# First attention of a decoder kernel: score products from two float32r parts, two heads per matmul pair, instead of three bf16 parts and one head

## The chip, the cores and the metric

The kernel runs on the 8 cores of one Trainium2 chip. Each core takes 8 of the 64 batches and runs the same program on its own data; the cores exchange nothing. The metric is the device time in microseconds of the slowest core.

## The reference, cut to what matters

Four residual blocks follow each other: a cross attention, a ternary feed-forward, a causal cross attention, and a workspace block. Only the first is changed:

```python
# x, ctx: (64, 128, 512); 128 channels, 8 heads of 16 channels, 512 positions
def _L0_xattn_ref(q, k, v):              # q = _layernorm(x, axis=-1), k = v = ctx
    qh = q.reshape(b * h, d // h, m)      # h = 8
    kh = k.reshape(b * h, d // h, -1)
    vh = v.reshape(b * h, c // h, -1)
    qk = jnp.einsum('bdm,bdn->bmn', qh, kh) * scale
    sm = jax.nn.softmax(qk, axis=-1)
    return jnp.einsum('bmn,bcn->bcm', sm, vh).reshape(b, c, m)
x = x + _L0_xattn_ref(_layernorm(x, axis=-1), ctx_2048, ctx_2048)
```

So each head multiplies a 16 x 512 query block with a 16 x 512 key block into 512 x 512 scores, in float32 accuracy.

## The kernel before, in words

**Parts.** The contraction over 16 channels is far shorter than the 128 rows of TensorE. A float32 value is split into three bf16 parts, and six of the nine part products are kept. POOL makes the parts (`q_split`, `k_split`, four instructions each per batch: round, rest, round, rest; the first batch's query by DVE), and DMAs copy them into `Q[i]` and `K[i]` ([98 rows, 8 heads, 512], bf16) at 16 rows per copy: six copies of 128 KB for the query, six for the key. Rows 96 and 97 of `K` are ones, and the same rows of `Q` hold the negated row maximum in two parts.

**Steps.** A group is 4 of a batch's 8 heads; the core has 16 groups, and step s works on several at once. All programs are written as a loop over steps (-8 to 17), each engine with its own order; semaphores join them.

- Maxima (group s+2): `Q` x `K` over 96 rows with a query tile as the stationary operand, two 512-column matmuls into two banks (L589), 8 such pairs per step; DVE reduces each pair to negated maxima (L485, 8 per step). Two pairs of banks alternate.
- Turn (group s+1): DVE splits the maxima in two parts (L489, L491), TensorE transposes them (L579), ScalarE copies them (L632), and ScalarE's DMA queue writes them into `Q` rows 96 and 97 (L644, two DMAs).
- Scores (group s): 16 matmuls over 98 rows (L566), one bank each from a ring of three, and 16 exponentials on ScalarE into `P` (L615). The step's first score matmul waits for the DMAs of L644.
- Values (group s-1): four times per step, 4 heads x 512 columns of float32 `P` times `V` in the four 32-column tiles (L599, two records per float32 matmul). ScalarE copies the sums out (L620) and stores them (L624).

TensorE's order inside a step, for k in 0 to 15: score k; at odd k a maxima pair; at k = 3 the turn before that pair; at k = 3, 7, 11, 15 the values.

**Beside it.** SyncE issues the loads of x, ctx and ctxT (L340 to L342), the copies of the parts (L354, L356; the first query's are on ScalarE's queue, L650) and weight loads (L332). DVE also does the layernorm moments of a coming batch every second step (L497, L500) and a sum over weights in steps 0 to 7 (L524). In steps 9 to 12 ScalarE rounds weights (L639) twice per step. The feed-forward of the first batches is interleaved into steps 14 and 15; the other blocks follow.

Of the kernel before, what the change touches and what calls it, by code (L numbers as in the profile page):

```python
# [16 lines left out]
F32 = mybir.dt.float32  # L17
BF16 = mybir.dt.bfloat16
# [176 lines left out]
def attention0(nc, st, banks, x, ctx, ctxT, ident, heads_out, ffn, x_res):  # L195
# [12 lines left out]
    KROW = 6 * D  # L208
    KALL = KROW + 2
    EPS = 1e-5  # L210
# [15 lines left out]
    spared["splits"] = nc.sbuf_base, 2 * NB * 3 * M * 2  # L226
# [4 lines left out]
    var_eps = sb("var_eps", [128, 1], F32)  # L231
# [3 lines left out]
    Q = [sb(f"Q{i}", [KALL, H, M], BF16) for i in range(NB)]  # L235
    spared["last_Q"] = nc.sbuf_base - H * M * 2, H * M * 2
    K = [sb(f"K{i}", [KALL, H, M], BF16) for i in range(NB)]
# [6 lines left out]
    max_parts = sb("max_parts", [128, 2, 2 * G * NT], BF16)  # L244
    max_rows = sb("max_rows", [2 * G * NT, 2, 128], BF16)
# [3 lines left out]
    w_ones, w_sums, w_total = sb("w_ones", [128, 128], F32), sb("w_sums", [128, 2, 4], F32), sb("w_total", [128, 2], F32)  # L249
# [13 lines left out]
    first_chain, first_ones = sem("first_chain"), sem("first_ones")  # L263
# [25 lines left out]
    def by_channel(t):  # L289
        return t.rearrange("(h d) m -> d h m", d=D)  # L290
# [14 lines left out]
    def turned(s):  # L305
        return ring(s, TURN)[0:2 * SCORES, 0:64].bitcast(BF16)
# [21 lines left out]
    def _(sp):  # L328
# [5 lines left out]
        def load_rows(s):  # L334
            if s.half(8) == 0 and s.exists(8):
# [4 lines left out]
                sp.dma_start(x_in[i][:, :], by_channel(x[b])).then_inc(x_loaded[i], 16)  # L340
                sp.dma_start(c_in[i][:, :], by_channel(ctx[b])).then_inc(c_loaded[i], 16)
                sp.dma_start(cT_in[i][:, :].rearrange("p (t c) -> p t c", t=NT), ctxT[b].rearrange("(t p) c -> p t c", p=128)).then_inc(cT_loaded[i], 16)  # L342

        def transfer_parts(s):
            if s.half(4) == 0 and s.exists(4):
                b, i = s.batch(4), s.slot(4)
                if s.k != -4:
                    sp.wait_ge(q_split_done, b + 1)
                sp.wait_ge(k_split_done, b + 1)
                at_least(sp, scores_filled, (b - (NB - 1)) * (2 * SCORES))  # L350

                if s.k != -4:
                    for n, part in enumerate((0, 0, 1, 1, 0, 2)):
                        sp.dma_start(Q[i][n * D:(n + 1) * D, :, :], q_split[:, i, part, :]).then_inc(Q_loaded[i], 16)  # L354
                for n, part in enumerate((0, 1, 0, 1, 2, 0)):
                    sp.dma_start(K[i][n * D:(n + 1) * D, :, :], k_split[:, i, part, :]).then_inc(K_loaded[i], 16)  # L356

# [45 lines left out]
    def _(pool):  # L403
        pool.memset(neg_half[:, :], -0.5).then_inc(preset, 1)
        pool.wait_ge(preset, 1)
        pool.memset(V[0][:, :, :, D:2 * D], 1.0).then_inc(preset, 1)
        pool.wait_ge(preset, 2)
        LINKS = 9
# [7 lines left out]
        def step(s):  # L416
            if s.half(6) == 0 and s.exists(6):
# [10 lines left out]
                if s.k == -6:  # L428
                    pool.sem_inc(pool_chain, 4)
            if s.half(6) == 0 and s.exists(6) and s.k != -6:  # L430
                b, i = s.batch(6), s.slot(6)
                link(3, pool.tensor_scalar(z[:, :], x_in[i][:, :], mean_var[:, i, 0:1], rstd[:, :], ALU.subtract, ALU.mult))
                at_least(pool, Q_loaded[i], s.lap(6) * 96)
                q = q_split[:, i]
                link(4, pool.tensor_scalar(q[:, 0, :], z[:, :], 1.0, 0.0, ALU.mult, ALU.add))
                link(5, pool.tensor_tensor(rest[:, 0, :], z[:, :], q[:, 0, :], ALU.subtract))
                link(6, pool.tensor_scalar(q[:, 1, :], rest[:, 0, :], 1.0, 0.0, ALU.mult, ALU.add))
                pool.tensor_tensor(q[:, 2, :], rest[:, 0, :], q[:, 1, :], ALU.subtract).then_inc(q_split_done, 1)
                pool.wait_ge(q_split_done, b + 1)
            if s.half(5) == 0 and s.exists(5):  # L440
# [5 lines left out]
                pool.wait_ge(c_loaded[i], s.lap(5) * 16 + 16)  # L446
                at_least(pool, K_loaded[i], s.lap(5) * 96)
                k = k_split[:, i]
                link(7, pool.tensor_scalar(k[:, 0, :], c_in[i][:, :], 1.0, 0.0, ALU.mult, ALU.add))
                link(8, pool.tensor_tensor(rest[:, 1, :], c_in[i][:, :], k[:, 0, :], ALU.subtract))  # L450
                link(9, pool.tensor_scalar(k[:, 1, :], rest[:, 1, :], 1.0, 0.0, ALU.mult, ALU.add))
                pool.tensor_tensor(k[:, 2, :], rest[:, 1, :], k[:, 1, :], ALU.subtract).then_inc(k_split_done, 1)
                pool.wait_ge(k_split_done, b + 1)
            if s.k == -3:
                for i in range(1, NB):
                    pool.memset(K[i][KROW:KALL, :, :], 1.0).then_inc(preset, 1)
                    pool.wait_ge(preset, 1 + 2 * i)
                    pool.memset(V[i][:, :, :, D:2 * D], 1.0).then_inc(preset, 1)
                    pool.wait_ge(preset, 2 + 2 * i)
# [4 lines left out]
            if s.k == SCALES:  # L464
                pool.memset(w_half[:, :], 0.5).then_inc(preset, 1)
                pool.wait_ge(preset, 1 + 2 * NB)
# [12 lines left out]
    def _(dve):  # L479
        def step(s):  # L480
            if s.exists(2):
                g, p = s.group(2), s.half(2)
                for u in range(2 * G):
                    dve.wait_ge(max_filled, g * (2 * G) + (u + 1))
                    dve.tensor_reduce(neg_max[:, p, 2 * u:2 * u + 2], max_ps[u % 2][:, :, :], AX.X, ALU.max,  # L485
# [3 lines left out]
                dve.tensor_copy(max_parts[:, p, 0:G * NT], neg_max[:, p, :]).then_inc(max_hi_done, 1)  # L489
                dve.wait_ge(max_hi_done, g + 1)  # L490
                dve.tensor_tensor(max_parts[:, p, G * NT:2 * G * NT], neg_max[:, p, :], max_parts[:, p, 0:G * NT],  # L491
                                  ALU.subtract).then_inc(max_parts_done, 1)
                dve.wait_ge(max_parts_done, g + 1)
            if s.half(7) == 0 and s.exists(7):
                b, i = s.batch(7), s.slot(7)
                dve.wait_ge(x_loaded[i], s.lap(7) * 16 + 16)
# [5 lines left out]
            if s.k == -7:  # L502
# [4 lines left out]
                dve.tensor_copy(q[:, 0, :], z[:, :]).then_inc(first_chain, 1)  # L507
                dve.wait_ge(first_chain, 2)
                dve.tensor_tensor(rest[:, 0, :], z[:, :], q[:, 0, :], ALU.subtract).then_inc(first_chain, 1)
                dve.wait_ge(first_chain, 3)  # L510
                dve.tensor_copy(q[:, 1, :], rest[:, 0, :]).then_inc(first_chain, 1)
                dve.wait_ge(first_chain, 4)
# [1754 lines left out]
```

## Time and profile before

| | |
|---|---|
| median of 3 runs | 625.96 us (624.71 to 628.21) |
| profiled execution, its slowest core (core 1) | span 628.5 us; the other cores 614.5 to 625.0 us |
| first maxima matmul to first turn | 25.1 to 37.1 us |
| turns of groups 0 to 15 | 37.1 to 236.9 us; group 1 at 48.0, group 9 at 158.0 |
| scores of the last group begin | 247.6 us |
| rest (feed-forward, second attention, workspace block) | to 628.5 us |

The times of a view are microseconds from the start of the span of that core. A group of instructions gives its busy time as a union (overlapping records count once) and the mean of one record; for TensorE a record goes on until its modelled end, so the start of the next one says when the array was free. "Idle before" is time in which the engine did nothing ahead of these instructions, with what ended the wait. PEclk is the granted TensorE clock as a share of 2.4 GHz.

### The profile page before, as it was taken

To read this page: it belongs to the slowest core of one execution; us is meant where nothing else is said; L and a number is where in the kernel's file an instruction comes from. 1 tells how busy PE (TensorE), PEld (TensorE's weight loads), DVE (VectorE), ACT (ScalarE), POOL (GpSimd) and SP (SyncE) were. 2 spreads that over 40 slices of the span, in tenths; PEclk is the share of its full clock that TensorE was granted. 3 is DMA by queue.
4 is the path that set the end of the run, shared out by engine and by line. 5 is a ranking of instruction groups with operands and counts; after the bars stand their busy time and mean duration, and the time that the engine had idled before them with its cause. 6 is when DMAs were issued, how large, how long until landed. Compare 5 with 4: busy or idle time off the path is not lost. (4 is left out here: it accounts for less than half of the span.)

```text
span 628.5 us, 9523 instructions; the slowest of 8 cores (614.5 to 628.5 us)
## 1 busy us (share of the span) xinstructions
PE 517.9 (82%) x3204; PEld 239.8 (38%) x3204; DVE 410.0 (65%) x661; ACT 337.4 (54%) x826; POOL 237.2 (38%) x310
## 2 busy tenths in 40 slices
PE   0386999988998997878987489998699898999982
PEld 0012222222222222268765245554436446354450
DVE  5597699888788883057877367788524734535535
ACT  0004577766678878557775088888212525444331
POOL 5976063361331146649411246362400211202404
PEclk9999799999899999788999799999799999999997
DMA  8999287968839424230000167440000000000101
GB/s 171 143 222 157 36 160 160 174 147 124 145 64 215 132 71 139 69 99 24 1 2 2 30 196 197 138 116 1 1 1 1 1 1 1 0 1 2 67 1 67
DMA packets 44400, 51.52 MB, mean 82 GB/s; under 512 B 8064, under 2 KB 29056, under 8 KB 44352
## 3 DMA queue, kind: packets, MB, share of 16 engines
q1 hardware_dynamic: 40160, 45.80, 35.1%
q10 hardware_dynamic: 4192, 5.12, 3.0%
q8 instruction: 26, 0.43, 0.3%
q14 instruction: 22, 0.18, 0.1%
HBM read 31.76 MB, written 6.42 MB: 61 GB/s over the span
## 5 line engine op out<-in xcount | busy, mean ns | idle before, releaser
L485 DVE TENSOR_REDUCE a_neg_max<-banks 128x2 f32<-128x1024 f32 x128 | 150.1, 1217 | 36.5 <-PE banks L589 36.4
L615 ACT ACTIVATE a_P<-banks 128x512 f32<-128x512 f32 x256 | 135.5, 609 | 68.0 <-PE banks L566 64.7
L589 PE MATMUL banks<-a_K,a_Q 96*128 96x512 bf16 x256 | 87.7, 429 | 28.5 <-DMA a_Q<-a_q_split 25.1
L566 PE MATMUL banks<-a_Q,a_K 98*128 98x512 bf16 x256 | 84.2, 404 | 14.6 <-DMA a_Q<-a_max_rows 9.9
L599 PE MATMUL banks<-a_P,a_V 128*32 128x512 f32 x512 | 72.5, 639 | 2.0 <-ACT a_out_sb L620 2.0
L566 PEld LDWEIGHTS banks<-a_Q,a_K 98*128 98x128 bf16 x256 | 21.7, 100 | 98.7 <-ACT a_P L615 58.4
L1527 ACT ACTIVATE c_P<-c_s_ps,c_bias 128x128 f32<-128x128 f32 x128 | 45.6, 374 | 5.1 <-DVE c_bias L1376 5.1
L589 PEld LDWEIGHTS banks<-a_K,a_Q 96*128 96x128 bf16 x256 | 22.9, 103 | 64.6 <-DMA a_Q<-a_q_split 25.1
L1371 DVE TENSOR_REDUCE c_s_ps<-c_s_ps 128x4 f32<-128x512 f32 x32 | 22.3, 696 | 16.2 <-PE c_s_ps L1449 16.1
L1447 PE MATMUL c_s_ps<-c_KD,c_qT 64*128 64x256 f32 x128 | 23.5, 444 | 5.9 <-ACT c_P L1527 4.7
L424 POOL TENSOR_SCALAR a_var_eps<-a_mean_var 128x1 f32<-128x1 f32 x8 | 1.5, 190 | 69.6 <-DVE a_mean_var L500 69.5
L1527 ACT ACTIVATION_READ_ACCUMULATOR c_P<-c_s_ps,c_bias 128x1 f32 x128 | 27.2, 213 | 0.0
L599 PEld LDWEIGHTS banks<-a_P,a_V 128*32 128x32 f32 x512 | 10.3, 110 | 29.2 <-issue 23.2
L1915 DVE COPY d_A<-d_F 128x512 f32<-128x512 f32 x16 | 11.1, 691 | 14.4 <-PE d_F L1966 14.4
L1806 DVE TENSOR_TENSOR d_y<-d_xb_ps,d_X 128x512 f32<-128x512 f32 x16 | 11.1, 692 | 14.4 <-PE d_xb_ps L1950 14.2
L2106 ACT ACTIVATE d_junk<-d_y 128x512 bf16<-128x512 f32 x16 | 10.1, 629 | 19.3 <-DVE d_y L1806 19.3
L1459 PE MATMUL c_pT_ps<-c_identf,c_P 128*128 128x128 f32 x128 | 19.7, 277 | 0.0
L2185 ACT ACTIVATE d_AT<-d_F 128x512 f32<-128x512 f32 x16 | 9.6, 597 | 16.7 <-PE d_F L2071 16.7
L1037 PE MATMUL banks<-b_q1T,w_up_ternary 128*128 128x128 bf16 x256 | 18.2, 237 | 0.0
L1982 PE MATMUL d_SC<-d_A,d_XT 128*128 128x128 f32 x128 | 15.4, 278 | 3.1 <-DVE d_A L1915 3.1
L998 PE MATMUL banks<-w_down_ternary,b_q2T 128*128 128x512 bf16 x64 | 15.1, 379 | 3.1 <-DVE x_res L959 3.1
L1037 PEld LDWEIGHTS banks<-b_q1T,w_up_ternary 128*128 128x128 bf16 x256 | 17.1, 108 | 0.9 <-issue 0.8
(285 smaller groups left out, 1057.8 us busy)
## 6 DMA issues: line engine op xcount, KB each, us to landing
a_K<-a_k_split SPq DMA_DIRECT2D x48, 128.0 KB, 8.7
a_Q<-a_q_split SPq DMA_DIRECT2D x42, 128.0 KB, 7.2
x_res<-in_w_upT_dram SPq DMA_DIRECT2D x8, 512.0 KB, 10.9
x_res<-in_w_downT_dram SPq DMA_DIRECT2D x8, 512.0 KB, 7.0
heads_out<-a_out_sb ACTq DMA_DIRECT2D x16, 256.0 KB, 2.3
w_first_in<-in_x_dram SPq DMA_DIRECT2D x14, 256.0 KB, 5.9
w_second_in<-in_ctx_dram SPq DMA_DIRECT2D x8, 256.0 KB, 6.9
w_third_in<-in_ctxT_dram SPq DMA_DIRECT2D x8, 256.0 KB, 8.1
```

What stands on the lines that cost most here:

```text
L485: dve.tensor_reduce(neg_max[:, p, 2 * u:2 * u + 2], max_ps[u % 2][:, :, :], AX.X, ALU.max, negate=True).then_inc(max_taken, 1)
L566: pe.matmul(ring(s, use_of(k))[:, :], K[i][:, h, n:n + 128], Q[i][:, h, :], start=True, stop=True).then_inc(scores_filled, 1)
L589: last = pe.matmul(max_ps[u % 2][:, j, :], Q[i][0:KROW, h, m:m + 128], K[i][0:KROW, h, :], start=True, stop=True)
L599: last = pe.matmul(pv_ps[32 * j:32 * j + 32, :], V[i][:, t, p * G + j, :], P[p][j][:, t, :], start=(t == 0), stop=(t == NT - 1))
L615: act.activation(P[p][k // NT][:, k % NT, :], ring(s, use_of(k))[:, :], ACT.Exp, scale=SCALE).then_inc(exp_done, 1)
L998: last = pe.matmul(out_ps[:, :], q2T[i][:, k, :], down[:, k, :], start=(k == 0), stop=(k == IK - 1))
L1037: last = pe.matmul(hT_ps[:, k, :], up[:, c, k * 128:(k + 1) * 128], q1T[i][:, c, :], start=(c == 0), stop=(c == CK - 1))
L1371: dve.tensor_reduce(s_ps[:, c % 2, 0, 256:260].rearrange("p (r g) -> p r g", r=2), s_ps[:, c % 2, :, 0:256].rearrange("p r (g k) -> p r g ...
L1447: pe.matmul(s_ps[:, c % 2, r, 0:256], qT[i][rows, c, :], KD[i][rows, c], start=True, stop=False)
L1459: last = pe.transpose(pT_ps[c % 2][:, g, :], P[:, i, c * G + g, :], identf[:, :])
L1527: act.activation(P[:, i, h, :], s_ps[:, c % 2, g // 2, g % 2 * 128:g % 2 * 128 + 128], ACT.Exp, scale=SCALE, bias=bias[:, i, h:h + 1], acc ...
L1982: last = pe.matmul(SC[:, b * 128:(b + 1) * 128], XT[i][:, c, b, :], A[:, c, b].rearrange("p c s -> p (c s)"), start=False, stop=(c == CK - ...
```

## The change

Queries and keys are split into two float32r parts (float32 storage, written by the engine rounded to the shorter mantissa), and three of the four part products are kept: 3 x 16 = 48 rows, with the two rows of maxima 50. That fits in 64 rows, so `Q[i]` and `K[i]` become [128, 4, 512] float32: rows 0 to 63 hold one head of a pair, rows 64 to 127 the other. Consecutive score matmuls, and the two matmuls of a maxima pair, use the two 64-row tiles in turn. Channels are loaded so that the two heads of a pair lie in the two partition halves. Instruction counts on TensorE, ScalarE and in the DVE reduces stay; POOL makes each split with two instructions instead of four. The splits lie in two buffers instead of three. Maxima parts are float32, and one DMA of L644 writes one part for both halves.

```diff
-    KROW = 6 * D
+    KROW = 3 * D
     KALL = KROW + 2
+    TILE = 64
-    q_split = sb("q_split", [128, NB, 3, M], BF16)
-    k_split = sb("k_split", [128, NB, 3, M], BF16)
+    q_split = sb("q_split", [128, 2, 2, M], F32)
+    k_split = sb("k_split", [128, 2, 2, M], F32)
-    Q = [sb(f"Q{i}", [KALL, H, M], BF16) for i in range(NB)]
+    Q = [sb(f"Q{i}", [128, H // 2, M], F32) for i in range(NB)]
     (K the same)
-        return t.rearrange("(h d) m -> d h m", d=D)
+        return t.rearrange("(c r d) m -> r d c m", r=2, d=D)
+    def tile_rows(t, i, r, rows, c, cols):
+        return t[i][r * TILE:r * TILE + rows, c, cols].bitcast(F32R)
...
-                sp.dma_start(x_in[i][:, :], by_channel(x[b])).then_inc(x_loaded[i], 16)
+                for r in range(2):
+                    sp.dma_start(x_in[i][r * TILE:(r + 1) * TILE, :], by_channel(x[b])[r]).then_inc(x_loaded[i], 16)
     (c_in the same)
...
-                    for n, part in enumerate((0, 0, 1, 1, 0, 2)):
-                        sp.dma_start(Q[i][n * D:(n + 1) * D, :, :], q_split[:, i, part, :]).then_inc(Q_loaded[i], 16)
+                    for n, part in enumerate((0, 0, 1)):
+                        for r in range(2):
+                            sp.dma_start(Q[i][r * TILE + n * D:r * TILE + (n + 1) * D, :, :],
+                                         q_split[r * TILE:(r + 1) * TILE, b % 2, part, :]).then_inc(Q_loaded[i], 16)
     (K the same with parts 0, 1, 0, and a wait for the ones in K ahead of it; Q[0] on ScalarE's queue the same)
...
-                at_least(pool, Q_loaded[i], s.lap(6) * 96)
-                q = q_split[:, i]
-                link(4, pool.tensor_scalar(q[:, 0, :], z[:, :], 1.0, 0.0, ALU.mult, ALU.add))
-                link(5, pool.tensor_tensor(rest[:, 0, :], z[:, :], q[:, 0, :], ALU.subtract))
-                link(6, pool.tensor_scalar(q[:, 1, :], rest[:, 0, :], 1.0, 0.0, ALU.mult, ALU.add))
-                pool.tensor_tensor(q[:, 2, :], rest[:, 0, :], q[:, 1, :], ALU.subtract).then_inc(q_split_done, 1)
+                at_least(pool, Q_loaded[(b - 2) % NB], ((b - 2) // NB + 1) * 96)
+                q = q_split[:, b % 2]
+                link(4, pool.tensor_scalar(q[:, 0, :].bitcast(F32R), z[:, :], 1.0, 0.0, ALU.mult, ALU.add))
+                pool.tensor_tensor(q[:, 1, :].bitcast(F32R), z[:, :], q[:, 0, :], ALU.subtract).then_inc(q_split_done, 1)
     (k_split the same; the first query's on DVE the same, from five instructions to three)
...
-                    pool.memset(K[i][KROW:KALL, :, :], 1.0).then_inc(preset, 1)
+                    for r in range(2):
+                        pool.memset(K[i][r * TILE + 32:(r + 1) * TILE, :, :], 1.0).then_inc(preset, 1)
...
-                    h, n = s.half(0) * G + k // NT, k % NT * 128
-                    pe.matmul(ring(s, use_of(k))[:, :], K[i][:, h, n:n + 128], Q[i][:, h, :],
+                    c, n, r = s.half(0) * 2 + k // (2 * NT), k // 2 % NT * 128, k % 2
+                    pe.matmul(ring(s, use_of(k))[:, :], tile_rows(K, i, r, KALL, c, slice(n, n + 128)), tile_rows(Q, i, r, KALL, c, slice(0, M)),
...
-                    for j in range(2):
-                        m = (u % 2 * 2 + j) * 128
-                        last = pe.matmul(max_ps[u % 2][:, j, :], Q[i][0:KROW, h, m:m + 128], K[i][0:KROW, h, :],
+                    for r in range(2):
+                        last = pe.matmul(max_ps[u % 2][:, r, :], tile_rows(Q, i, r, KROW, c, slice(m, m + 128)), tile_rows(K, i, r, KROW, c, slice(0, M)),
...
-                        act.dma_start(Q[i][KROW + t:KROW + t + 1, p * G:(p + 1) * G, :],
+                        act.dma_start(Q[i][KROW + t:KROW + t + TILE + 1:TILE, p * 2:p * 2 + 2, :],
```

The first batch's ones (`K[0]`, `V[0]`) are set by POOL and DVE at the very start and in step -5 with the two swapped over.

## Rows read from the trace of the kernel before

**Rows 1.** Windows: length, busy of each engine (instructions), PEclk, DMA share, GB/s.

```profile
24.00:48.00 24.00, 19.13 (x40) 3.33 (x40) 21.31 (x22) 1.73 (x4) 18.36 (x16) 1.00 1.04 196
48.00:158.00 110.00, 97.99 (x492) 27.17 (x491) 92.32 (x98) 71.65 (x145) 45.35 (x52) 0.94 0.79 136
158.00:172.00 14.00, 13.81 (x67) 3.59 (x66) 9.52 (x15) 8.40 (x19) 3.56 (x6) 0.84 0.93 148
172.00:224.00 52.00, 48.45 (x260) 12.80 (x259) 43.33 (x50) 42.90 (x81) 12.32 (x13) 1.00 0.56 124
```

**Rows 2.** The page's costliest groups: those of the first attention.

```profile
L485 DVE TENSOR_REDUCE a_neg_max<-banks 128x2 f32<-128x1024 f32 x128 | 150.1, 1217 | 36.5 <-PE banks L589 36.4
L615 ACT ACTIVATE a_P<-banks 128x512 f32<-128x512 f32 x256 | 135.5, 609 | 68.0 <-PE banks L566 64.7
L589 PE MATMUL banks<-a_K,a_Q 96*128 96x512 bf16 x256 | 87.7, 429 | 28.5 <-DMA a_Q<-a_q_split 25.1
L566 PE MATMUL banks<-a_Q,a_K 98*128 98x512 bf16 x256 | 84.2, 404 | 14.6 <-DMA a_Q<-a_max_rows 9.9
L599 PE MATMUL banks<-a_P,a_V 128*32 128x512 f32 x512 | 72.5, 639 | 2.0 <-ACT a_out_sb L620 2.0
```

**Rows 3.** Timeline of TensorE in step 11 to 12: start, length, instructions.

```profile
208.06 0.60 PE L589 MATMUL banks<-a_K,a_Q 96*128 96x512 bf16 x2
208.58 1.07 PE L599 MATMUL banks<-a_P,a_V 128*32 128x512 f32 x8
209.58 0.60 PE L566 MATMUL banks<-a_Q,a_K 98*128 98x512 bf16 x2
```

**Rows 4.** Timeline of ScalarE's DMA queue and DVE in step 2.

```profile
79.66 0.36 ACTq L624 DMA_DIRECT2D heads_out<-a_out_sb  x1
80.76 4.61 DVE L485 TENSOR_REDUCE a_neg_max<-banks 128x2 f32<-128x1024 f32 x4
81.39 1.15 ACTq L644 DMA_DIRECT2D a_Q<-a_max_rows  x2
```

**Rows 5.** Groups and timeline of the second attention's float32 pairs in 64-row tiles.

```profile
L1447 PE MATMUL c_s_ps<-c_KD,c_qT 64*128 64x256 f32 x128 | 23.5, 444 | 5.9 <-ACT c_P L1527 4.7
364.58 0.70 PE L1447 MATMUL c_s_ps<-c_KD,c_qT 64*128 64x256 f32 x4 [0.89 <-ACT c_P L1527]
365.21 0.39 PE L1449 MATMUL c_s_ps<-c_farb,c_identb 128*128 128x256 bf16 x2
```

**Rows 6.** Groups of weight loads, bf16 and float32.

```profile
L589 PEld LDWEIGHTS banks<-a_K,a_Q 96*128 96x128 bf16 x256 | 22.9, 103 | 64.6 <-DMA a_Q<-a_q_split 25.1 <-DVE a_neg_max L485 19.1 <-issue 4.8
L1447 PEld LDWEIGHTS c_s_ps<-c_KD,c_qT 64*128 64x128 f32 x128 | 10.2, 192 | 17.1 <-issue 8.0 <-ACT c_P L1527 7.5 <-DMA c_KD<-in_ctxT_dram 1.6
```

**Rows 7.** Windows in which only part copies, or mostly loads, run; DMA issues; L644's landing.

```profile
30.00:33.00 3.00, 2.71 (x6) 0.31 (x6) 3.00 (x3) 0.00 (x0) 2.71 (x4) 1.00 1.14 117
41.00:45.00 4.00, 3.52 (x8) 0.54 (x7) 4.00 (x4) 0.00 (x0) 2.39 (x3) 1.00 1.18 375
DMA to landing us min/median/max: 1.6/6.0/12.0
```

**Rows 8.** Timeline: the first query and its copies, and the wait of step 1.

```profile
6.92 0.89 SPq L342 DMA_DIRECT2D w_third_in<-in_ctxT_dram  x1
9.76 1.26 DVE L511 CAST a_q_split<-a_rest 128x512 bf16<-128x512 f32 x1
10.76 3.78 SPq L356 DMA_DIRECT2D a_K<-a_k_split  x6
12.06 3.99 ACTq L650 DMA_DIRECT2D a_Q<-a_q_split  x6
25.14 1.89 PE L589 MATMUL banks<-a_K,a_Q 96*128 96x512 bf16 x4 [25.14 <-DMA a_Q<-a_q_split]
49.67 1.14 ACTq L644 DMA_DIRECT2D a_Q<-a_max_rows  x2
62.23 1.03 PE L566 MATMUL banks<-a_Q,a_K 98*128 98x512 bf16 x2 [5.36 <-DMA a_Q<-a_max_rows]
```

More of the change, by code:

```diff
@@ L17 @@
 F32 = mybir.dt.float32
+F32R = mybir.dt.float32r
 BF16 = mybir.dt.bfloat16
@@ L305, in turned @@
     def turned(s):
-        return ring(s, TURN)[0:2 * SCORES, 0:64].bitcast(BF16)
+        return ring(s, TURN)[0:2 * SCORES, 0:128]
     def wait_ring(pe, s, use):
@@ L428, in step @@
                 if s.k == -6:
[L429 removed]
+                    pool.sem_inc(pool_chain, 2)
             if s.half(6) == 0 and s.exists(6) and s.k != -6:
@@ L445, in link @@
                     pool.wait_ge(pool_chain, b * LINKS + n)
[L446 to L452, printed above, removed]
+                pool.wait_ge(c_loaded[i], s.lap(5) * 32 + 32)
+                at_least(pool, K_loaded[(b - 2) % NB], ((b - 2) // NB + 1) * 96)
+                k = k_split[:, b % 2]
+                link(5, pool.tensor_scalar(k[:, 0, :].bitcast(F32R), c_in[i][:, :], 1.0, 0.0, ALU.mult, ALU.add))
+                pool.tensor_tensor(k[:, 1, :].bitcast(F32R), c_in[i][:, :], k[:, 0, :], ALU.subtract).then_inc(k_split_done, 1)
                 pool.wait_ge(k_split_done, b + 1)
@@ L455, in step @@
                 for i in range(1, NB):
-                    pool.memset(K[i][KROW:KALL, :, :], 1.0).then_inc(preset, 1)
-                    pool.wait_ge(preset, 1 + 2 * i)
+                    for r in range(2):
+                        pool.memset(K[i][r * TILE + 32:(r + 1) * TILE, :, :], 1.0).then_inc(preset, 1)
+                        pool.wait_ge(preset, 3 * i + r)
                     pool.memset(V[i][:, :, :, D:2 * D], 1.0).then_inc(preset, 1)
-                    pool.wait_ge(preset, 2 + 2 * i)
+                    pool.wait_ge(preset, 3 * i + 2)
             if s.half(3) == 0 and s.exists(3) and s.k != -3:
@@ L506, in step @@
                 dve.wait_ge(first_chain, 1)
[L507 removed]
+                dve.tensor_copy(q[:, 0, :].bitcast(F32R), z[:, :]).then_inc(first_chain, 1)
                 dve.wait_ge(first_chain, 2)
[L509 to L512, printed above, removed]
[L513 removed]
+                dve.tensor_tensor(q[:, 1, :].bitcast(F32R), z[:, :], q[:, 0, :], ALU.subtract).then_inc(q_split_done, 1)
             if s.k == -5:
[L515 removed]
+                dve.memset(V[0][:, :, :, D:2 * D], 1.0).then_inc(v_ones, 1)
                 dve.wait_ge(ident_loaded, 32)
@@ L585, in step @@
                     at_least(pe, max_taken, g * (2 * G) + (u - 1))
-                    h = s.half(2) * G + u // 2
-                    for j in range(2):
-                        m = (u % 2 * 2 + j) * 128
-                        last = pe.matmul(max_ps[u % 2][:, j, :], Q[i][0:KROW, h, m:m + 128], K[i][0:KROW, h, :],
+                    c, m = s.half(2) * 2 + u // NT, u % NT * 128
+                    for r in range(2):
+                        last = pe.matmul(max_ps[u % 2][:, r, :], tile_rows(Q, i, r, KROW, c, slice(m, m + 128)), tile_rows(K, i, r, KROW, c, slice(0, M)),
                                          start=True, stop=True)
@@ L611, in step @@
                     g, p = s.group(0), s.half(0)
-                    if k < NT:
-                        at_least(act, pv_done, (g - 2) * NT + (k + 1))
+                    if k < 2 * NT and k % 2 == 0:
+                        at_least(act, pv_done, (g - 2) * NT + (k // 2 + 1))
                     act.wait_ge(scores_filled, g * SCORES + (k + 1))
-                    act.activation(P[p][k // NT][:, k % NT, :], ring(s, use_of(k))[:, :], ACT.Exp, scale=SCALE).then_inc(exp_done, 1)
+                    act.activation(P[p][k // (2 * NT) * 2 + k % 2][:, k // 2 % NT, :], ring(s, use_of(k))[:, :], ACT.Exp, scale=SCALE).then_inc(exp_done, 1)
                 if s.exists(-2) and k == 1:
@@ L648, in _ @@
         act.wait_ge(q_split_done, 1)
-        for n, part in enumerate((0, 0, 1, 1, 0, 2)):
-            act.dma_start(Q[0][n * D:(n + 1) * D, :, :], q_split[:, 0, part, :]).then_inc(Q_loaded[0], 16)
+        for n, part in enumerate((0, 0, 1)):
+            for r in range(2):
+                act.dma_start(Q[0][r * TILE + n * D:r * TILE + (n + 1) * D, :, :],
+                              q_split[r * TILE:(r + 1) * TILE, 0, part, :]).then_inc(Q_loaded[0], 16)
         yield from run_quarters(-1, GROUPS + 1, step)
```

49 lines of the change are left out of this document (27 added, 22 removed).

## The prediction

> **What bounds the kernel now.** I read the windows of the page first, then the costliest groups, then TensorE's timeline, then the DMA views. The change touches only the first attention, up to about 275 us of the 628.5; the 353 us behind it stay.
>
> In the windows [rows 1] three stages differ. The first, from the turn of group 1 (48.0) to that of group 9 (158.0), is eight steps of 13.75 us. DVE is busy 92.3 of these, TensorE 98.0 by overlapping records, ScalarE 71.7. From 172 to 224 (four steps of 13.0 us, with the rounding of weights) ScalarE is busy 42.9 of 52. In 24 to 48 DVE is nearly full and TensorE waits for it. In the groups [rows 2] the reader sees who waits: DVE 36.5 us and ScalarE 68.0 us for TensorE's matmuls, TensorE 9.9 us for the DMA of the maxima.
>
> How full TensorE is comes from its timeline [rows 3]. Two bf16 matmuls of 512 columns take 0.60 us to the end of the last; a record's latency is 0.39 to 0.43, so they are 0.215 apart. The maxima pair at 208.06 is followed by the values at 208.58 (0.52: 0.43 and 0.09 for the switch), and these by the next score at 209.58 (1.00). A step is therefore 32 x 0.215 = 6.9, four times 1.09 = 4.4, and about 0.4 for the turn with its two switches: 11.7 us. DVE needs 92.3 / 8 = 11.5 in steps with a weight sum. Since TensorE works in order and its values hold back maxima and scores by 1.1 us while the ring of three is drained, the two floors do not overlap fully, and the step is longer than either. Wherever DVE or ScalarE is already the floor, a faster TensorE gives only their idle time.
>
> **The change, part by part.**
>
> *Score and maxima matmuls.* Two things are not in the trace: what a float32r record costs, and whether its pairs overlap in 64-row tiles. For the second there is a close row: the float32 pairs of the second attention [rows 5]. 128 records of 444 ns are 56.8 us, but busy is 23.5: they overlap. Four records of 256 columns end in 0.70 and the next kind starts after 0.63, where four in a row at 0.21 each (below) are 0.85 without any first load. So two row tiles run together; I take full overlap, a pair for the price of one record plus 0.01. For the record: a float32 matmul is two records, and the values [rows 3] run eight records (two waves of four tiles) in 1.00 less the switch, 0.43 per wave of 512 columns. The bounds of one float32r record are thus 0.215 (bf16) and 0.43 (a float32 record). I take 0.215: it is one record with one part product, as bf16's, where a float32 record does two. Then a maxima pair is 0.22, eight are 1.8 (3.4 before); scores are 1.8 if paired and 3.4 if ScalarE frees ring banks one by one.
>
> The weight load is slower: 103 ns for bf16, 192 for float32 [rows 6]. The Trainium skill has a rule against this change here (TensorE: Matmul & The Clock Gate, on weight-path modes): the fast weight load is on only for types other than FP32. If no load were hidden, 32 x 0.09 = 2.9 us per step would be given back, half of what the pairs save. The rows of float32 pairs show the loads beside the matmuls (10.2 us of loads beside 23.5), so only the first after a switch counts: five per step x 0.09 = 0.45. TensorE's step: 1.8 + (1.8 to 3.4) + 4.4 + 0.4 + 0.45 = 8.9 to 10.5 us, below DVE's 11.5.
>
> *What that gives, by DVE's and ScalarE's idle time.* 48 to 158: DVE idle is 110.0 - 92.3 = 17.7. Kept idle: about 0.25 per step where the turn's switches and loads come between two maxima pairs, 2; and DMA waits that stay, 4 (below). Gain 11.7. 158 to 172: ScalarE needs 8.4 and 1.5 for issuing DMAs (1.15 for L644 and 0.36 for L624, in which it does nothing else [rows 4]), DVE 9.5; idle 4.5, of which 3 gained. 172 to 224: ScalarE 42.9 + 4 x 1.5 = 48.9 of 52: at most 3.1, I take 2. After 224: one step before the last group, 1. 24 to 48: DVE idle 2.7, mostly ahead of the first matmul; 0.3. Together 18.0. The last group's scores (from 247.6) and its values go at ScalarE's rate: nothing.
>
> *Part copies.* Twelve copies of 128 KB per batch, as before, but each row of a part is 2 KB, not 1 KB. While only such copies run, the engines are full at 117 GB/s; loads in longer rows reach 375 GB/s [rows 7]. A batch's 1.57 MB takes 13.4 us at the first rate and 4.2 at the second, the bounds; I take 9, nearer the first, since both ends stay in SBUF. L644's small DMAs land 6.0 us after issue in the median and 12.0 at most [rows 7]. In step 1 the wait is plain: issued at 49.67 behind a burst of copies, landed at 62.2; TensorE idled 5.36 us and then ran some us at half clock (PEclk 0.94 in the window [rows 1, 8]). A burst of 9 us ends such waits by about half: hence 4 of the roughly 8 us of DVE idle kept.
>
> L644 itself writes 8 KB for 4 and two partitions for one; its own time lies below its shortest landing, 1.6; taken at nothing, up to 1 us if the wait ends the step.
>
> *The start.* Maxima begin at 25.14, when the first query's last copy lands, issued at 12.06 to 16.05 [rows 8]. The stretch 9.76 to 12.06 on DVE (a rounding and a rest) goes, the load of x comes as two issues of 0.6: the query's copies start 1.7 earlier. SyncE has six more load issues ahead of the key's: it was free at 7.8 and will be at about 11.4, against 10.76. So the key may be 0.7 later and lands last. With the DMA engines full in this stretch, what counts is the burst: 0 to -5.5, I take -3.
>
> *The rest at nothing.* POOL's four fewer instructions per batch: POOL is busy 45 of 110 us [rows 1], off the path, and if the cover is gone it can only be earlier. Two split buffers for three: POOL waits for copies issued two batches back, over a step earlier and landed by then; if not, the next part copies come late and a maxima pair waits, as in step 1. The two extra loads per batch are 1.2 us of SyncE's queue per two steps, in which it issues for some 10 us; behind them are only part copies that are not due for two steps. The ones in `K` are more bytes on POOL but before 37 us, beside the DVE-bound maxima.
>
> Sum: 18.0 + 3 = 21.0 us off the profiled 628.5 gives 607.5. That execution is 2.5 above the median of the runs; part of that is waits for DMAs, which the sum has already taken off, so I take off 1.5 more, not 2.5: 606 us (-3.2%).
>
> **The rivals.**
>
> *The copies stay at 117 GB/s.* For: both ends are in SBUF and only 16 partitions are written per copy, which 2 KB rows don't change. Then bursts stay 13 us, and shorter steps meet L644's landing: the eight steps stay near 110, the start stays. Left: 3 + 2 + 1 + some 2 where no burst stands = 8 to 10: 618 us.
>
> *A float32r record takes as long as a float32 one (slower).* Place: TensorE in steps 0 to 15. A maxima pair is then 0.44, a score 0.43: 3.5 + (3.5 paired, 6.9 single) + 5.25 = 12.3 to 15.7 us per step, where TensorE needs 11.7 now. With half the scores single 14.0, for 14 steps now 13.5 on average, and the waits for DMA on top as they are (0.5 a step): +14, 640 us. For: the same four bytes per element are read. Against: a float32 record does two part products. With scores single a step is 5.25 + 24r; it decides from r = 0.34. A rule of the Trainium skill bears on it (FP8 and Floating Point Precision, notes on TensorE's precision): true FP32 is four passes, while a reduced form reads the four bytes and goes on in about 22 bits; by it this rival falls. No row shows such a record.
>
> *Pairs don't overlap, or their loads are not hidden.* Without overlap a step of TensorE is 11.7 + 0.45; with overlap and every load bare it is 1.8 + 3.4 + 4.8 + 2.9 = 12.9 at most. Either way only the copies gain: 620 us.
>
> *More than I take:* all waits for L644 go and the start gives its 5.5: 17.7 - 1 + 4.5 + 3.1 + 1.3 + 0.3 + 5.5 = 31: 596 us.
>
> **How the numbers follow.** Chances: forecast 0.62 (its own range 599 to 614), copies unchanged 0.14, slow record 0.14, no overlap 0.03, more 0.07. What a measurement of this kernel can tell from no change is about 0.5%, 3 us. Faster: 0.62 + 0.12 + 0.06 = 0.80. Same: 0.02 of the copies' case, 0.02 of no overlap, 0.02 of the slow record and 0.01 = 0.07. Slower: 0.13, nearly all the slow record. The range 595 to 624 holds the forecast, the copies' case, most of no overlap and of "more", some 0.82.
>
> **What would show it.** Right: L566 and L589 records of one pair start within 0.02 us with 0.39 to 0.45 us each; DVE busy above 11.2 of each step in 48 to 158, and turns 12 us apart; GB/s in a pure copy window near 170; first maxima at 22; turns of steps 9 to 12 still 12.4 or more apart, since ScalarE fills them. Wrong: records above 0.5 us; ScalarE and DVE idle for TensorE as long as now; L566 waiting for `a_max_rows` in most even steps. The largest single doubt is the record's length, the second the copies' rate.

## The result, and the profile after

The changed kernel takes 701.5 us in the median of five runs (696.5 to 732.8), against 626.3 (624.7 to 629.3) for the kernel before in the same comparison: a ratio of 1.118, 95% interval 1.113 to 1.124. The prediction was 606 us. It was wrong in sign. The ratios here and below leave out executions in which the cores of one die ran longer at a lower clock than those of the other: here the first, which is the profiled one (696.5), and the last (732.8) of the five.

The first view is that of the cores: us from the first to the last instruction, and the mean granted TensorE clock.

```profile
core 0: 625.1 us, clock 0.949
core 3: 694.7 us, clock 0.969
core 4: 693.1 us, clock 0.969
core 5: 653.4 us, clock 0.878
core 7: 674.7 us, clock 0.877
```

The cores of one execution differ by 70 us; before they lay between 614.5 and 628.5. The slowest, core 3, shows no low clock here. That is the trap of this profile, and it comes apart below.

The windows of core 3, which answer to [rows 1] (length, busy of PE, PEld, DVE, ACT, POOL with instructions, PEclk, DMA share, GB/s):

```profile
24.00:48.00 24.00, 16.05 (x47) 6.62 (x43) 22.86 (x24) 2.82 (x7) 12.72 (x14) 1.00 0.96 236
48.00:158.00 110.00, 110.00 (x384) 39.17 (x382) 72.96 (x75) 55.34 (x112) 26.00 (x29) 1.00 0.42 99
158.00:172.00 14.00, 14.00 (x51) 4.61 (x50) 8.93 (x9) 6.77 (x14) 0.62 (x1) 1.00 0.56 146
172.00:224.00 52.00, 52.00 (x185) 17.78 (x181) 32.31 (x40) 26.87 (x52) 8.52 (x11) 1.00 0.34 60
337.00:695.00 358.00, 297.57 (x2098) 180.24 (x2098) 212.71 (x431) 179.01 (x518) 114.17 (x166) 0.95 0.14 42
```

In 48 to 158 TensorE is busy 110 of 110 us and runs 384 matmuls where it ran 492 in 98 us; DVE and ScalarE fall to 73 and 55. The engine that the change was to relieve has become the bound. The work behind the attention still takes 358 us: all of the loss is in the attention. From the first values matmul to the start of the last core 3 needs 278.1 us (57.3 to 335.4), where the slowest core before needed 203.2 (66.1 to 269.3). That is 75 more, less 9 for an earlier first group: the 66 us between the spans.

The page's groups of core 3, which answer to [rows 2]:

```profile
L498 DVE TENSOR_REDUCE a_neg_max<-banks 128x2 f32<-128x1024 f32 x128 | 155.1, 1224 | 98.0 <-PE banks L598 97.1
L624 ACT ACTIVATE a_P<-banks 128x512 f32<-128x512 f32 x256 | 136.4, 603 | 134.4 <-PE banks L576 133.8
L598 PE MATMUL banks<-a_K,a_Q 48*128 48x512 f32 x256 | 109.5, 692 | 28.2 <-DMA a_K<-a_k_split 23.3
L576 PE MATMUL banks<-a_Q,a_K 50*128 50x512 f32 x256 | 126.7, 727 | 2.4 <-DMA a_Q<-a_rest 1.4
L608 PE MATMUL banks<-a_P,a_V 128*32 128x512 f32 x512 | 117.6, 1009 | 3.1 <-ACT a_out_sb L629 3.1
```

The last line shows the cause. The values matmuls were not changed, yet a record takes 1009 ns where it took 639. TensorE's timeline of core 3 around 158 us (start, length, instructions) shows one quarter of a step; the kernel before has the same values group once, right after its wait for the maxima, and its next one:

```profile
157.13 0.79 PE L576 MATMUL banks<-a_Q,a_K 50*128 50x512 f32 x2
157.73 0.63 PE L598 MATMUL banks<-a_K,a_Q 48*128 48x512 f32 x2
158.16 1.25 PE L576 MATMUL banks<-a_Q,a_K 50*128 50x512 f32 x2
158.62 1.21 PE L598 MATMUL banks<-a_K,a_Q 48*128 48x512 f32 x2
159.76 1.93 PE L608 MATMUL banks<-a_P,a_V 128*32 128x512 f32 x8
161.62 0.79 PE L576 MATMUL banks<-a_Q,a_K 50*128 50x512 f32 x2
```

```profile
66.09 1.94 PE L599 MATMUL banks<-a_P,a_V 128*32 128x512 f32 x8
67.96 1.03 PE L566 MATMUL banks<-a_Q,a_K 98*128 98x512 bf16 x2
70.90 1.06 PE L599 MATMUL banks<-a_P,a_V 128*32 128x512 f32 x8
```

```profile
100.00:135.00 35.00, 31.68 (x187) 11.27 (x183) 33.03 (x35) 25.33 (x51) 9.53 (x11) 1.00 0.89 177
150.00:185.00 35.00, 35.00 (x125) 11.42 (x126) 21.28 (x27) 18.87 (x37) 5.48 (x6) 0.50 0.48 69
185.00:250.00 65.00, 65.00 (x227) 21.73 (x227) 39.87 (x44) 37.36 (x68) 14.26 (x13) 0.50 0.37 99
```

It ran at full clock until TensorE idled 1.43 us at 143.5 (a wait for a ring bank at the turn of step 7, which the kernel before has too), fell to 0.50, and stayed there for over 100 us in which TensorE's records leave no break. The Trainium skill (TensorE: Matmul & The Clock Gate, What's actually happening) says that the default state is throttled and activity releases it, by how busy the engine has been. The kernel before fits that: where the same stall takes its clock down, it is back within 3 to 7 us. The changed kernel does not: by its records TensorE is busy 65 of 65 us at 0.50. Here the measurement decides; what the engine does while it is busy matters as well.

Counted over all cores, by the first record of each of the 64 values groups: 288 of 512 quarters are at half clock, 23 of 512 before.

**The second finding is on core 0**, which was at full clock for most of the attention and was hardly faster: its steps take 12.4 and 12.1 us in turn, the undisturbed ones before 12.8 and 11.9. Its quarter on TensorE, and ScalarE's exponentials in it:

```profile
104.58 0.50 PE L576 MATMUL banks<-a_Q,a_K 50*128 50x512 f32 x2
104.92 0.40 PE L598 MATMUL banks<-a_K,a_Q 48*128 48x512 f32 x2
105.16 0.40 PE L576 MATMUL banks<-a_Q,a_K 50*128 50x512 f32 x1
105.77 0.50 PE L576 MATMUL banks<-a_Q,a_K 50*128 50x512 f32 x1 [0.21 <-ACT a_P L624]
105.77 0.72 PE L598 MATMUL banks<-a_K,a_Q 48*128 48x512 f32 x2
106.42 1.07 PE L608 MATMUL banks<-a_P,a_V 128*32 128x512 f32 x8
107.42 0.50 PE L576 MATMUL banks<-a_Q,a_K 50*128 50x512 f32 x2
```

```profile
105.12 2.07 ACT L624 ACTIVATE a_P<-banks 128x512 f32<-128x512 f32 x4 [0.78 <-PE banks L576]
```

The quarter is a loop: first score to first exponential 0.54 us, exponential to the freed bank 0.65, fourth score and the maxima pair behind it 0.65, values 1.00. Together 2.84 us, which is the quarter (104.58 to 107.42), and also 2.83 before, when TensorE's throughput set it. A faster pair does not shorten it: TensorE waits 0.21 us for ScalarE, and ScalarE 0.78 for TensorE.

### The profile page after: what moved, and what is told of

Same layout as the page of the kernel before. It is cut to its first block and busy times, and to the rows that moved or that the text cites. A ratio compares the mean times of both kernels' runs of the same rounds, so it can differ in the third digit from the quotient of the medians.

```text
span 694.7 us, 9512 instructions; the slowest of 8 cores (625.1 to 694.7 us)
## 1 busy us (share of the span) xinstructions
PE 597.9 (86%) x3204; PEld 285.5 (41%) x3204; DVE 409.5 (59%) x660; ACT 338.2 (49%) x826; POOL 214.7 (31%) x282
## 5 line engine op out<-in xcount | busy, mean ns | idle before, releaser
L498 DVE TENSOR_REDUCE a_neg_max<-banks 128x2 f32<-128x1024 f32 x128 | 155.1, 1224 | 98.0 <-PE banks L598 97.1
L598 PE MATMUL banks<-a_K,a_Q 48*128 48x512 f32 x256 | 109.5, 692 | 28.2 <-DMA a_K<-a_k_split 23.3
L576 PE MATMUL banks<-a_Q,a_K 50*128 50x512 f32 x256 | 126.7, 727 | 2.4 <-DMA a_Q<-a_rest 1.4
L608 PE MATMUL banks<-a_P,a_V 128*32 128x512 f32 x512 | 117.6, 1009 | 3.1 <-ACT a_out_sb L629 3.1
L576 PEld LDWEIGHTS banks<-a_Q,a_K 50*128 50x128 f32 x256 | 56.0, 289 | 137.0 <-ACT a_P L624 66.3
L598 PEld LDWEIGHTS banks<-a_K,a_Q 48*128 48x128 f32 x256 | 47.9, 313 | 39.1 <-DMA a_Q<-a_q_split 23.3
L440 POOL TENSOR_SCALAR a_early<-a_mean_var 128x1 f32<-128x1 f32 x8 | 2.0, 254 | 91.6 <-DVE a_mean_var L513 91.5
L608 PEld LDWEIGHTS banks<-a_P,a_V 128*32 128x32 f32 x512 | 12.6, 135 | 38.6 <-issue 28.3
```

What stands on the lines that cost most here:

```text
L498: dve.tensor_reduce(neg_max[:, p, u:2 * 2 * G:2 * G], max_ps[u % 2][:, :, :], AX.X, ALU.max, negate=True).then_inc(max_taken, 1)
L576: pe.matmul(ring(s, use_of(k))[:, :], tile_rows(K, i, r, KALL, c, slice(n, n + 128)), tile_rows(Q, i, r, KALL, c, slice(0, M)), start=True ...
L598: last = pe.matmul(max_ps[u % 2][:, r, :], tile_rows(Q, i, r, KROW, c, slice(m, m + 128)), tile_rows(K, i, r, KROW, c, slice(0, M)), start ...
L608: last = pe.matmul(pv_ps[32 * j:32 * j + 32, :], V[i][:, t, p * G + j, :], P[p][j][:, t, :], start=(t == 0), stop=(t == NT - 1))
```

## The experiments

All are variants of the changed kernel or of the one before. In the table, half clock is the number of the 512 values groups (64 on each core) whose first record is a half-clock one; the quarter is the usual distance of two values groups at the clock that prevails.

| kernel | us, median | ratio to before (95%) | half clock | quarter, us |
|---|---|---|---|---|
| before | 626.3 | | 23 | 2.83 |
| changed | 701.5 | 1.118 (1.113 to 1.124) | 288 | 4.49 or 2.84 |
| e1 same tile in a row | 769.2 | 1.229 (1.223 to 1.234) | 495 | 5.57 |
| e2 before, 48 and 50 rows | 754.8 | 1.206 (1.202 to 1.210) | 491 | 5.39 |
| e5 before, those rows in pairs | 719.9 | 1.150 (1.145 to 1.154) | 455 | 4.87 |
| e3 one filler per two scores | 642.5 | 1.027 (1.023 to 1.031) | 18 | 3.17 |
| e4 float32r, all 128 rows | 636.1, one run | | 4 | 3.08 |
| e9 62 and 64 rows | 631.3 | 1.006 (1.003 to 1.009) | 37 | 2.84 |
| e7, e13 maxima first | 624.9 (one run), 621.2 | e13: 0.989 (0.985 to 0.992) | 55, 45 | 2.61 |
| e6 as e7, with fillers | 692.6 | 1.106 (1.094 to 1.117) | 177 | 2.88 or half clock |
| e15 as e2, maxima first | 754.3 | 1.201 (1.194 to 1.207) | 485 | 5.39 |
| e14 before, maxima first | 625.4 | 0.996 (0.993 to 0.999) | 9 | 2.84 |
| e12 62 and 64 rows, maxima first | 617.3 | 0.983 (0.981 to 0.986) | 35 | 2.61 |

**e1: consecutive matmuls in the same 64-row tile**, so that nothing runs side by side.

```
-c, n, r = s.half(0) * 2 + k // (2 * NT), k // 2 % NT * 128, k % 2
+c, n, r = s.half(0) * 2 + k // (2 * NT), k % NT * 128, k // NT % 2
```

> The changed kernel with consecutive matmuls in the same 64-row tile (the heads in the order of the kernel before), so that no score or maxima matmuls overlap; type, rows, copies and POOL work as changed. Theory A (the two-tile pairs are what keeps TensorE at half clock through the first attention): the clock rises early on all cores as before the change, a maxima pair takes 0.43 us at full clock, steps take about 12.5 us, 615 to 630 us in all. Theory B (the few rows in use, 50 of 128, do it) and theory C (the float32r type does it): half clock stays as in the changed kernel, a step takes over 20 us without the overlap, 730 us or more.

769 us, half clock on every core up to the last steps (495 of 512 groups). The pairs are not what keeps the clock down; without them it is worse.

**e2: the kernel before with 50 and 48 of its 98 and 96 rows.** The edit leaves half of the part products out of scores and maxima, and the maxima out of the scores; instructions, order and type stay.

```
-pe.matmul(..., K[i][:, h, n:n + 128], Q[i][:, h, :], ...)
+pe.matmul(..., K[i][0:50, h, n:n + 128], Q[i][0:50, h, :], ...)
```

> The kernel before with its bf16 score matmuls over 50 rows and maxima matmuls over 48, instead of 98 and 96: it leaves out half of the part products and the maxima in the scores. Theory B (few rows): half clock stays for most of the first attention, 680 us or more. Theories A (two-tile pairs) and C (float32r): the clock as before the change, 622 to 630 us.

This is the run that settles most. Nothing but the number of rows differs, and it costs 129 us. The same window of core 3 in this kernel and in the kernel before:

```profile
100.00:135.00 35.00, 35.00 (x109) 7.55 (x102) 19.15 (x21) 14.63 (x29) 10.53 (x12) 1.00 0.35 83
```

```profile
100.00:135.00 35.00, 33.77 (x184) 9.06 (x184) 31.89 (x34) 25.21 (x51) 18.83 (x22) 1.00 0.80 180
```

109 matmuls instead of 184 in 35 us, with TensorE busy all the time. The starts say the same as the records: eight matmuls 0.43 us apart and 1.87 us of values fill 5.3 of the quarter's 5.39. bf16 and unpaired, it has neither of the changed kernel's two novelties.

**e5: few rows in alternating halves of the array, bf16**: scores over rows 0 to 49 and 64 to 97, maxima over 0 to 47 and 64 to 95. The second half has fewer rows than e2's matmuls, so both the pairs and the rows differ from e2.

```
-pe.matmul(..., K[i][:, h, n:n + 128], Q[i][:, h, :], ...)
+pe.matmul(..., K[i][k % 2 * 64:(50, 98)[k % 2], h, n:n + 128], Q[i][k % 2 * 64:(50, 98)[k % 2], h, :], ...)
```

> The kernel before with bf16 matmuls alternating between rows 0 to 49 and rows 64 to 97, so that scores and maxima run as two-tile pairs in bf16: it leaves out part products and maxima. Theory A (two-tile pairs): half clock stays on most cores for much of the first attention, 660 to 700 us. Theory C (float32r): clock as before the change, and a gain of the size that I forecast, 600 to 612 us. Theory B (few rows): half clock too, so this run alone does not part A from B.

720 us, 4.87 us per quarter at half clock on nearly all quarters. bf16 pairs overlap too (0.61 us for two scores at half clock, 1.03 in e2), and again pairing shortens the quarter and does not bring the clock up.

**e3: one extra matmul** of all 128 rows (bf16, identity) ahead of every second score, into the bank that the score then overwrites.

```
+if k % 2 == 0:
+    keep_busy(pe, ring(s, use_of(k))[:, :], identb, 1)
```

> The changed kernel with one extra bf16 matmul of 128 rows and 512 columns (the identity) ahead of each even score, 8 per step, into the bank that the score then overwrites. If the half clock is the whole loss: TensorE gets to full clock in the first steps and stays, a step takes 12 us, 600 to 612 us, whatever the cause among A, B and C. If something else than the clock costs (record length, copies), it is slower than the changed kernel by the extra work: 8 x 0.43 = 3.4 us a step, 750 us.

Full clock nearly everywhere, for 642.5 us: 59 us won back by adding work. The quarter is 3.17, which is 2.84 and 0.33 for the filler that lies in the loop behind the values.

**e4: float32r over all 128 rows**, in e1's order. Both heads' rows enter each product, so scores are sums of two heads'.

```
-return t[i][r * TILE:r * TILE + rows, c, cols].bitcast(F32R)
+return t[i][0:128, c, cols].bitcast(F32R)
```

> The changed kernel with consecutive matmuls in one head's order as in e1, but each float32r score and maxima matmul over all 128 rows (both heads of a pair at once: the scores are then sums of two heads, which is not what is to be computed; Q is set to zero first). Theory B (few rows keep half clock; type and pairs do not): full clock from the first step on, as in the kernel before, a matmul 0.215 us apart from the next, steps 12 to 13 us, 620 to 632 us. Theory C (float32r itself): half clock, steps of 22.9 us as in e1, 767 us.

636 us and full clock. The type by itself does not keep the clock down. The run also bounds what the longer weight loads cost when no tile alternates: the quarter is 3.08 against 2.83 of bf16, 0.25 for eight matmuls. Each load still runs beside a matmul (core 0, both engines):

```profile
93.17 0.73 PE L581 MATMUL banks<-a_Q,a_K 128*128 128x512 f32 x2
93.51 0.42 PEld L604 LDWEIGHTS banks<-a_K,a_Q 128*128 128x128 f32 x2
93.73 0.62 PE L604 MATMUL banks<-a_K,a_Q 128*128 128x512 f32 x2
```

That the 0.03 us per matmul is the load's is argued, since the type and the rows differ from bf16's as well.

**e9: 62 and 64 rows.** The second row of the maxima goes to row 62 and 63 and rows 48 to 61 of `Q` are zero, so the result does not change.

```
-KROW = 3 * D
+KROW = 62
+for q0 in Q:
+    dve.memset(q0[:, :, :], 0.0).then_inc(zeros, 1)
```

> The changed kernel with every tile used over more of its 64 rows: the maxima in rows 62 and 63 of the tile, rows 48 to 61 of Q zero (of K one), so scores run over 64 rows and maxima over 62, at the same number of columns and the same products. It sets Q to zero at the start (DVE, some 4 us later start). Theory B: more rows raise the clock in more steps and cores, for nothing on TensorE; the less half clock, the nearer to 625 us. If zeros in the added rows do not count: as the changed kernel, 695 to 705 us.

631.3 us. Of the 75 us of the loss, 70 are gone with fourteen rows of zeros per tile. TensorE's timeline of core 3 shows the clock rise inside the third quarter of step 0:

```profile
70.43 1.94 PE L612 MATMUL banks<-a_P,a_V 128*32 128x512 f32 x8
72.29 0.79 PE L580 MATMUL banks<-a_Q,a_K 64*128 64x512 f32 x2
73.77 1.05 PE L602 MATMUL banks<-a_K,a_Q 62*128 62x512 f32 x2
74.75 1.06 PE L612 MATMUL banks<-a_P,a_V 128*32 128x512 f32 x8
75.75 0.50 PE L580 MATMUL banks<-a_Q,a_K 64*128 64x512 f32 x2
```

The half-clock quarter was 4.49 us, as in the changed kernel; only the rows differ. The first reductions come at 29.3 to 30.2 us, 2 to 5 later than before (25.2 to 27.5), since DVE writes the zeros ahead of the first query; that is about the rest of the distance to the kernel before.

**e7 and e13: maxima first.** The second maxima pair of each quarter goes ahead of the score that waits for its bank.

```
 for k in range(SCORES):
+    if k % 4 == 3:
+        maxima(s, k)
     ... score k ...
-    if s.exists(2) and k % 2 == 1:
-        ... maxima pair ...
+    if k % 4 == 1:
+        maxima(s, k)
```

> The changed kernel with the second maxima pair of each quarter ahead of the score that waits for a ring bank (score 3, 7, 11, 15) instead of behind it. Theory D (at full clock a quarter is set by a loop: score, exponential, the fourth score that needs its bank, maxima pair, values, next score; 2.84 us in the changed kernel's full-clock steps): where a core is at full clock, the quarter falls by the maxima pair to 2.5 us or to DVE's own 2.6 to 2.9. Rival: TensorE's throughput sets it, then nothing changes. The clock stays as in the changed kernel, since the matmuls are the same: 690 to 705 us.

> The same kernel as e7 (48 and 50 rows, maxima first), timed in rounds since e7 was one run of 624.9 us. If this order itself keeps TensorE's clock up with 48 and 50 rows, all runs lie at 620 to 630. If the clock with few rows stands on an edge and e7 was a lucky run, the runs scatter between 625 and 700, and cores are at half clock for parts of the attention, as they are in the changed kernel. I take the second for the likelier (2 in 3).

The quarter falls to 2.61 as the loop says: 0.22 less behind the fourth score. What I had not expected is the clock, with 48 and 50 rows. e7 gave 624.9 us, and e13, which I took for likely to scatter, 619.9 to 621.7 in three of four timed runs. The clock rises after one to three quarters, and after the stall of step 7 it is back within three; single quarters at half clock come besides (the sixth or seventh on five cores of e13). In this order the half-clock quarter is 4.07 us (core 3 of e7):

```profile
57.89 1.94 PE L614 MATMUL banks<-a_P,a_V 128*32 128x512 f32 x8
59.76 0.79 PE L591 MATMUL banks<-a_Q,a_K 50*128 50x512 f32 x2
60.35 0.63 PE L574 MATMUL banks<-a_K,a_Q 48*128 48x512 f32 x2
60.77 0.63 PE L591 MATMUL banks<-a_Q,a_K 50*128 50x512 f32 x1
60.78 1.05 PE L574 MATMUL banks<-a_K,a_Q 48*128 48x512 f32 x2
61.24 0.79 PE L591 MATMUL banks<-a_Q,a_K 50*128 50x512 f32 x1
61.96 1.94 PE L614 MATMUL banks<-a_P,a_V 128*32 128x512 f32 x8
```

The same sixteen records in 4.07 instead of 4.49 us: two more of them overlap across the tiles.

**e6: e7 with a filler ahead of that maxima pair.**

```
+if k % 4 in FILL and s.k >= 0:
+    keep_busy(pe, max_ps[u % 2][:, 0, :], identb, 1)
```

> As e7, with one extra bf16 matmul of 128 rows (identity, 512 columns) per quarter ahead of that maxima pair, into the bank that the pair then overwrites: 4 per step, inside the wait for the ring. If 4 extra matmuls hold the clock, and theory D is right: full clock, quarters of 2.6 to 2.9 us, steps near DVE's 11.5 to 12.0 us, 612 to 620 us, faster than the kernel before. If the clock falls now and then: 630 to 660 us. Rival to D: quarters of 3.1 us as in e3, 640 us.

A miss: 692.6 us. The quarter at full clock is 2.88, so the filler was not hidden in the wait, and single cores stayed at half clock for long (20.8 us per step). One filler in each quarter did not hold the clock here where two did in e3. The trace shows one thing that I had left out: the filler makes the half-clock quarter longer, 5.13 us against e7's 4.07 and the changed kernel's 4.49 (core 4):

```profile
99.72 1.94 PE L618 MATMUL banks<-a_P,a_V 128*32 128x512 f32 x8
104.86 1.93 PE L618 MATMUL banks<-a_P,a_V 128*32 128x512 f32 x8
```

So what e7 had gained was lost again. That this is why the clock stayed down is not shown: e3's half-clock quarter is longer still (5.25), with two fillers in it, and its clock rose.

**e15: e2 with the maxima first**, to ask what the order does by itself (the rows and products that e2 leaves out are left out).

> The kernel before with 50 and 48 of its rows in use, as e2, which leaves the third-part products out of the scores and maxima, now with the maxima of each quarter's second half ahead of the score that waits for its bank. It asks why the changed kernel keeps full clock in this order (e7, e13) with the same few rows. Theory E: the order matters only as far as it lets 64-row tiles overlap more and so shortens the half-clock quarter (4.49 us in the changed kernel, 4.07 in e7); these whole-array matmuls cannot overlap, the half-clock quarter stays at 5.39 us, TensorE stays at half clock: 745 to 760 us, as e2. Rival F: the order itself brings the clock up, whatever the tiles: full clock from the first quarters on, 615 to 640 us. E 2 in 3.

754 us, half clock. With whole-array matmuls the order cannot shorten the half-clock quarter (5.39 in both), and it does not bring the clock up. So e7's clock is no effect of the order alone; that it comes from the shorter quarter is consistent with both runs and not shown beyond them.

**e14: the kernel before with the maxima first**, a control for the loop.

> The kernel before (three bf16 parts, 96 and 98 rows) with the same reordering: the maxima matmuls of each quarter's second half ahead of the score that waits for its bank. If the ring loop sets the changed kernel's quarter only, because its TensorE has less to do, the kernel before, whose TensorE is busy 98 of 110 us, gains little: 0.985 to 1.005 of its time, 617 to 629 us. If the ring loop set the quarter of the kernel before too (its quarter is 2.83 us as well), its steps fall from 12.35 to 11.9 and the time to about 610 to 617.

0.4% faster, its quarter 2.84: there TensorE's throughput sets the quarter and the order has next to nothing to give.

**e12: both causes taken away**, e9's rows and e7's order, the zeros written where GpSimd and VectorE were idle.

```
+pool.memset(Q[0][:, :, :], 0.0).then_inc(first_zeros, 1)
+for q0 in Q[1:]:
+    dve.memset(q0[:, :, :], 0.0).then_inc(zeros, 1)
```

> The changed kernel with both causes taken away: 62 and 64 rows in use (the second row of maxima in rows 62 and 63, zeros between), and the maxima pair of each quarter ahead of the score that waits for its bank; the zeros are written by GpSimd and VectorE where they were idle. If few rows (the clock) and the ring loop (the quarter of 2.84 us) are the two causes and independent: full clock on all cores but for the first one or two quarters and about quarter 28, steps of 11.6 and 12.4 us, the first reduction at 24.5 instead of 29.4, so 631 less 5 for the start and 4 to 10 for the steps: 616 to 622 us, faster than the kernel before. If the clock of the maxima-first order is a matter of luck and 62 rows do not secure it: single cores at half clock and over 640 us.

617.3 us, 1.7% faster than the kernel before and 12% faster than the changed one. All eight of its cores lie between the two shown here, and the window of core 0 shows DVE busy 100 of 110 us, which is what the change was made for:

```profile
core 0: 616.4 us, clock 0.962
core 7: 609.5 us, clock 0.965
```

```profile
48.00:158.00 110.00, 101.61 (x562) 40.14 (x558) 100.32 (x113) 80.53 (x162) 32.70 (x39) 0.97 0.60 141
```

## Why the prediction was wrong, point by point

**The step that failed** is the one that priced TensorE's new step: "1.8 + (1.8 to 3.4) + 4.4 + 0.4 + 0.45 = 8.9 to 10.5 us, below DVE's 11.5". Every term is a duration at full clock, and the sum takes for granted that the clock stays there. Half clock was named only for the few us after the wait in step 1. The runs showed in its place 18.7 us per step (core 3), at half clock, for as long as 53 quarters. That the rows were what had to be watched is shown by e2 (rows alone: 129 us lost), by e9 (rows back as zeros: 70 us regained) and by e1, e4 and e5, which clear the pairs and the type. The rows are not all of it: with the same 48 and 50 rows e7 and e13 kept full clock in another order. No rival held this case. The profile of before contained the warning in part: full clock with 96 and 98 rows said nothing about 48 and 50.

**A second step failed**, too small to change the sign: "Wherever DVE or ScalarE is already the floor, a faster TensorE gives only their idle time." It counted their idle time as recoverable, and so took 11.7 us off 48 to 158. Core 0 was at full clock there, and its eight steps (turns at 48.5 and 147.3) took 98.8 us, close to the 98.3 of the sum, but that is luck: the eight steps of cores 3 and 4 before took 100.2 and 101.2 already, and most of the profiled core's 110 was stalls of its own. Against those cores core 0 gained about 2 us: the loop through the ring bank, ScalarE and the values held the quarter at 2.84. I had named that loop (values that hold back scores "while the ring of three is drained") without adding up its links. e7, e13 and e12 show it: 2.61, and steps of 11.6 and 12.4 us.

**The float32r record: right.** In e4 matmuls of 128 rows follow each other 0.24 us apart, the bf16 distance plus 0.03; record lengths at full clock are 0.39 to 0.40 us. The rival "slow record", at 0.14, my largest single doubt, did not come.

**The pairs: right.** At full clock the maxima pair holds TensorE for 0.24 us (104.92 to 105.16; 0.22 taken), two scores end in 0.50.

**The loads: right in kind.** They take 182 to 192 ns at full clock (192 in [rows 6]) and lie beside the matmuls; in e4, where no tile alternates, the quarter is 0.25 longer. The Trainium skill (TensorE: Matmul & The Clock Gate, The mechanism) says that a weight load overlaps matmuls in flight only when its row group differs. This case's traces do not agree: in e4 all matmuls use all rows, their loads take 0.19 us, and the matmuls still start 0.24 us apart (bf16: 0.215). The measurement decides: most of a load was hidden there too.

**The copies: better than taken.** Issued from 38.6 to 46.2 us, they run at 197 GB/s with the engines full, in core 3:

```profile
43.00:46.00 3.00, 2.08 (x6) 1.14 (x6) 2.76 (x6) 1.28 (x3) 0.42 (x2) 1.00 1.06 197
```

[rows 7] had 117, and I predicted near 170. The DMA share of 48 to 158 fell from 0.71 to 0.60 on core 0, at nearly the same speed of work, and TensorE's wait for the maxima's DMA from 9.9 us (0.8 to 6.6 on the seven other cores) to 1.7 or less. That rival, 618 us with unchanged copies, fell.

**The start: overestimated.** First reductions came at 24.0 to 27.3 us on the eight cores, 25.2 to 27.5 before: about 1 us, not 3.

**The base: stalls of one core were counted as every step's.** The 13.75 us per step of the profiled core held more stalls than the others' (12.5 to 13.4); the undisturbed pattern is 12.8 and 11.9. Since the slowest core sets the time, part of that is real. e12 measures what the idea was worth on this kernel with both failures mended: 10.7 us by the medians of its comparison (628.0 to 617.3), half of the 20 predicted. The last values of its slowest core start 16 us before those of the slowest core before (252.9 against 269.3), but what follows takes 363.6 us there against 359.2; why was not tried.

## What to carry to other kernels

A change that makes matmuls use fewer rows of the array can cost TensorE its full clock while the engine is busy without a break. Before trusting a sum of durations at full clock, ask for each stage whether what fills the array stays as it was; if not, padding with zero rows is cheap to try (here fourteen rows gave back 70 of 75 us). Read the clock off the length of a matmul whose shape did not change, on every core: PEclk shows 1.00 until its first event. And before an engine's idle time is counted as a gain, add up the loop through the buffers that ties it to the others, here score, exponential, freed bank, score, values.

## What the hardware showed that I had not expected

- TensorE at half clock for 100 us (150 to 250, core 5) and longer (start to 303, core 3) while its records leave no break. Zero rows bring the clock back (e9) as filled rows do.
- Within one execution of the changed kernel, cores with the same program rose after 1 quarter (core 0) or after 53 (core 3). With a few rows more, or with two more matmuls overlapped, all rose within three quarters of their first. What decides between these was not settled, and e6 is not explained.
- Copies of float32 rows of 2 KB within SBUF moved 197 GB/s, of bf16 rows of 1 KB 117 GB/s, both with the DMA engines full.
- A float32r matmul of 512 columns is one record and takes the time of a bf16 one within 0.03 us (e4).
